# A graph network layer whose row gathers on GpSimd are paced by their own landings, with half the slots

### Which function is being tuned?

```python
def _L0_gnn_ref(h, edge_index, distances, fw1, fb1, fw2, fb2, pw, pb, mw1, mb1, mw2, mb2):
    ...
    src, dst = (edge_index[0], edge_index[1])          # 400,000 edges, dst sorted
    num_atoms = h.shape[0]                             # 12,500 nodes of 128 features
    width = CUTOFF / NUM_RBF * 0.5                     # CUTOFF 10, NUM_RBF 50
    centers = jnp.linspace(0.0, CUTOFF, NUM_RBF)
    rbf = jnp.exp(-(distances[:, None] - centers) ** 2 / (2.0 * width * width))
    cut = 0.5 * (jnp.cos(jnp.pi * distances / CUTOFF) + 1.0) * (distances <= CUTOFF).astype(h.dtype)
    W = (jax.nn.silu(rbf @ fw1 + fb1) @ fw2 + fb2) * cut[:, None]
    messages = (h[src] @ pw + pb) * W
    agg = jax.ops.segment_sum(messages, dst, num_segments=num_atoms)
    return h + (jax.nn.silu(agg @ mw1 + mb1) @ mw2 + mb2)
edge_index = jnp.stack([src, dst])
x = _layernorm(x + _L0_gnn_ref(x, edge_index, edge_weight, ...), axis=-1)
```

### What was edited?

The slots for gathered rows go from eight macros to four. The fourth gather of a macro reports to a semaphore of its own, and from the fifth macro on GpSimd waits, ahead of a macro's gathers, until the first three gathers of the macro before have landed. The turn of the second early macro moves on TensorE from ahead of the first layer to behind the second layer of macro 0, and its copy on ScalarE behind the first silu.

```diff
--- before.py
+++ after.py
@@ -53,7 +53,7 @@
 TABLE_SLOTS = TABLE_TILES * P
 FIRST_EMPTIED = P
 REST_EMPTIED = TABLE_TILES - FIRST_EMPTIED
-SLOT_MACROS = 8
+SLOT_MACROS = 4
 GATHERED_TILES = max(SLOT_MACROS * MACRO, 2 * UNIT)
 
 
@@ -404,6 +404,7 @@
         selected = sem("selected")
         dist_stored = sem("dist_stored")
 
+        last_gathered = [sem(f"last_gathered{i}") for i in range(SLOT_MACROS)]
         early_turned = sem("early_turned")
         early_t_ready = sem("early_t_ready")
         early_projected = sem("early_projected")
@@ -700,9 +701,13 @@
                     pool.wait_ge(proj_table, 1)
                 if m >= SLOT_MACROS:
                     pool.wait_ge(main.msg_ready, m - SLOT_MACROS + 1)
+                if m >= SLOT_MACROS:
+
+                    pool.wait_ge(main.gathered[(m - 1) % SLOT_MACROS], 16 * (MACRO - 1) * ((m - 1) // SLOT_MACROS + 1))
                 for t in range(MACRO):
                     gather_tile(src_tab[k % 2], c + t, MACRO * (m % SLOT_MACROS) + t,
-                                main.gathered[m % SLOT_MACROS], x if m < EARLY else proj)
+                                main.gathered[m % SLOT_MACROS] if t < MACRO - 1 else last_gathered[m % SLOT_MACROS],
+                                x if m < EARLY else proj)
 
             pool.wait_ge(outside_ready, 1)
             outside = pool.value_load(outside_i[0:1, 0:1], min_val=0, max_val=2 * P)
@@ -810,8 +815,7 @@
                 nc.scalar.activation(gathered[:, MACRO * m:MACRO * (m + 1), :].rearrange("p t f -> p (t f)"),
                                      ps_early[:, :], ACT.Copy).then_inc(early_ready, 1)
 
-            for m in range(EARLY):
-                early_turned_rows(m)
+            early_turned_rows(0)
             act.wait_ge(lanes_ready, 1)
             radial(main, 0, 0, 32)
             early_rows(0)
@@ -821,6 +825,7 @@
                     radial(main, unit, unit % 2, 32 * (unit // 2 + 1), min(MACRO, MACROS - MACRO * unit))
                 silu(main, m, m % 2)
                 if m + 1 < EARLY:
+                    early_turned_rows(m + 1)
                     early_rows(m + 1)
                 nodes(m)
             for m in range(MACROS, MACROS + 4):
@@ -1002,7 +1007,8 @@
                 if i == SLICES - 5:
                     turn_src(main, 0, GROUP_SIZES[0])
             def early_turn(m):
-                pe.wait_ge(main.gathered[m], 16 * MACRO)
+                pe.wait_ge(main.gathered[m], 16 * (MACRO - 1))
+                pe.wait_ge(last_gathered[m], 16)
                 if m >= 1:
                     pe.wait_ge(early_t_ready, m)
                 for t in range(MACRO):
@@ -1011,8 +1017,7 @@
                 last.then_inc(early_turned, 1)
 
             turn_rows(main, 0, GROUP_SIZES[0])
-            for m in range(EARLY):
-                early_turn(m)
+            early_turn(0)
             pe.wait_ge(weights_loaded, 16 * 8)
             pe.wait_ge(biases_ready, 1)
 
@@ -1047,6 +1052,7 @@
             for m in range(MACROS):
                 second_layer(main, m, m)
                 if m + 1 < EARLY:
+                    early_turn(m + 1)
                     early_project(m + 1)
                 if m >= 1:
                     sum_tiles(m - 1)
@@ -1367,6 +1373,9 @@
                 dve.wait_ge(p.w_ready, macro + 1)
                 if early:
                     dve.wait_ge(early_ready, macro + 1)
+                elif p is main:
+                    dve.wait_ge(p.gathered[slot], gathers // MACRO * (MACRO - 1))
+                    dve.wait_ge(last_gathered[slot], gathers // MACRO)
                 else:
                     dve.wait_ge(p.gathered[slot], gathers)
                 V.tensor_tensor(message[:, n % 2, :], ps_w[n % 2][:, :],
```

### What did one profiled run look like?

The page is one execution under the profiler, slowest core; times in us unless marked ns, Lnnn a source line. Parts: engine busy times, 40 slices in busy tenths (PEclk is TensorE's granted clock), DMA queues, the critical chain, the costliest instruction groups (busy, mean ns, idle before and its releaser), DMA issues.

```text
span 1015.6 us, 11714 instructions
## 1 busy us (share of the span) xinstructions
PE 661.9 (65%) x3617; PEld 566.7 (56%) x3617; DVE 554.1 (55%) x1897; ACT 346.4 (34%) x482; POOL 568.0 (56%) x634
## 2 busy tenths in 40 slices
PE   7753785454674577678717686784577668777883
PEld 6642774343564465566616575673466556666672
DVE  6751892334782353489516456892465444444574
ACT  7732432221232223333505242350233432451542
POOL 5276737375637666664565666627566566666600
PEclk9965788576787578777858886887678797788897
DMA  8863522321403232231223232112232132223221
GB/s 265 289 163 109 156 69 73 76 62 41 102 26 84 49 89 64 59 93 36 74 67 116 78 77 57 46 44 91 65 113 67 60 123 80 59 84 117 41 64 44
DMA packets 52596, 88.10 MB, mean 87 GB/s; under 512 B 11253, under 2 KB 28894, under 8 KB 52527
## 3 DMA queue, kind: packets, MB, share of 16 engines
q0 software_dynamic: 18768, 38.75, 15.3%
q1 hardware_dynamic: 33509, 48.40, 15.2%
q10 hardware_dynamic: 250, 0.13, 0.1%
HBM read 71.48 MB, written 15.75 MB: 86 GB/s over the span
## 4 chain that ended last, share of the span: by engine, by line
DVE 27%; another core or an unknown queue 27%; PE 19%; issue 14%; DMA 4%; ACT 4%; DVEq 2%; POOL 1%; SPq 1%; POOLq 0%
PE ps_sum L952 6%; DVE member L1363 5%; PE ps_w L940 5%; PE ps_h L931 4%; DVE agg L1388 4%; DVE near_dist L1204 3%; DVE near_ids L1205 2%; DVE ps_prepare L1201 2%; DMA dist_bc<-tile_dist 2%; DVE move L1203 2%; DVE message L1372 1%; PE ps_node L974 1%; PE ps_w L937 1%; DVEq L1378 1%
## 5 line engine op out<-in xcount | busy, mean ns | idle before, releaser
L672 POOL DMA_INDIRECT gathered<-proj_rows,src_tab x552 | 535.5, 970 | 302.8 <-issue 159.6
L952 PE MATMUL ps_sum<-member,message 128*128 128x64 f32 x1120 | 179.9, 315 | 214.4 <-DVE agg L1388 144.4
L952 PEld LDWEIGHTS ps_sum<-member,message 128*128 128x128 f32 x1120 | 169.2, 231 | 227.6 <-issue 164.3
L1372 DVE TENSOR_TENSOR message<-ps_w,gathered 128x512 f32<-128x512 f32 x140 | 96.5, 689 | 324.6 <-remote 224.3
L777 ACT ACTIVATE act_t<-ps_h 128x512 f32<-128x512 f32 x140 | 82.8, 595 | 461.2 <-remote 253.5
L940 PEld LDWEIGHTS ps_w<-fw_sb,act_t 128*128 128x128 f32 x1120 | 180.1, 228 | 31.2 <-issue 18.7
L931 PE MATMUL ps_h<-rbf,fw_halves 128*128 128x256 f32 x560 | 193.6, 479 | 1.3 <-issue 1.3
L940 PE MATMUL ps_w<-fw_sb,act_t 128*128 128x128 f32 x1120 | 177.8, 310 | 2.0 <-issue 1.9
L1363 DVE TENSOR_SCALAR member<-iota_f,dst_tab,cut_tab 128x64 f32<-128x64 f32 x560 | 162.2, 333 | 0.2 <-issue 0.2
L1388 DVE TENSOR_TENSOR agg<-agg,ps_sum 128x64 f32 x368 | 81.2, 221 | 92.5 <-remote 76.5
L931 PEld LDWEIGHTS ps_h<-rbf,fw_halves 128*128 128x128 f32 x560 | 119.6, 237 | 14.8 <-issue 1.6
(11 more groups left out here) (180 smaller groups left out, 575.3 us busy)
## 6 DMA issues: line engine op xcount, KB each, us to landing
dist_bc<-tile_dist SPq DMA_DIRECT2D x66, 204.0 KB
gathered<-proj_rows,src_tab POOLq DMA_INDIRECT x552
x_ring<-in_x SPq DMA_DIRECT2D x24, 256.0 KB, 5.4
proj_rows<-x_ring SPq DMA_DIRECT2D x24, 256.0 KB, 4.1
x_ring<-in_x SPq DMA_DIRECT2D x24, 250.0 KB
out_nodes<-x_ring SPq DMA_DIRECT2D x22, 250.0 KB
thirds<-slot_tables SPq DMA_DIRECT2D x4, 384.0 KB
slot_tables<-emptied SPq DMA_DIRECT2D x3, 436.0 KB
```

Source lines behind the costliest of these rows:

```text
L672: nc.gpsimd.indirect_dma_start(out=gathered[:, slot, :], out_offset=None, in_=rows, in_offset=bass.IndirectOffsetOnAxis(ap=table[:, c:c + ...
L952: last = nc.tensor.matmul(ps_sum[:, at:at + WINDOW], message[:, m % 2, t * P:(t + 1) * P], member[:, m % 2, t, :], start=(t % n == 0), sto ...
L1372: V.tensor_tensor(message[:, n % 2, :], ps_w[n % 2][:, :], gathered[:, MACRO * slot:MACRO * (slot + 1), :].rearrange("p t f -> p (t f)"), ...
```

### How long did it take before?

| what | value |
|---|---|
| median of 3 runs | 1018.43 us (1017.21 to 1022.27) |
| profiled execution | 1017.88 us |
| its span | 1015.6 us |
| PE, PEld busy | 661.9 us (65%), 566.7 us (56%) |
| DVE, ACT busy | 554.1 us (55%), 346.4 us (34%) |
| POOL busy | 568.0 us (56%) |
| mean granted TensorE clock | 0.777 of full speed |
| chain that ended last | DVE 27%, another core or an unknown queue 27%, PE 19%, issue 14% |

### What did the forecast say?

From 63 to 964 us GpSimd and VectorE together were taken to pace the kernel. The sum was 1018 - 73 - 63 + 55 = 937 us, with perhaps 10 us off for a shorter tail; expected 925 us, 865 to 1025 us.

### What happened to the run time?

Change in run time: +3.5%.

The changed kernel takes 1058.01 us in the median of 10 runs (1052.27 to 1064.74), the kernel before 1021.76 us (1017.21 to 1026.43) in the same rounds: a ratio of 1.0352, 95% interval 1.0318 to 1.0385. The forecast was 925 us, 865 to 1025 us.

A forecast was written before the change was run, and what follows sets the result against it.

The forecast's parts named there:

- the size of the rest: GpSimd's wait ahead of a macro's gathers for landed ones: 0.1 us expected, 0.4 us allowed, 55 us in all.
- one scatter whose waiting load started 2.64 us after it: Scatter at 306.37 us, load at 309.01 us; taken as landing time for a macro's third gather, landing at 5.16 us.
- The strongest way to lose: Gathers under load land some 2 us later; rest over 2 us in each of 138 macros, about 1110 us; slower 0.19.
- The scatters' waits: Five scatters on GpSimd waiting for VectorE to compact edges; all 73.3 us should vanish with four slots.
- The long stalls of VectorE: VectorE's 224.3 us ahead of the message, releaser unnamed; claimed to look like a consequence of GpSimd's run ahead.
- the run that the forecast read: GpSimd issuing 28 gathers without pause, 153.44 to 188.55 us, while VectorE stands; the message goes on at 193.01 us.
- GpSimd's wait on full slots: GpSimd waiting for VectorE's message with eight slots full, 126.6 us; half supposed to go, 63 us in the sum.
- The shorter tail: Stretch behind the last gather; claimed it may give 10 us.
- Moving the second early macro: Frees TensorE and ScalarE some 4 us sooner at the start, little of it on the path.

### Why was the prediction wrong?

**Main cause: the rest.** With the wait for the last macro's landings taken away, and everything else of the change kept, the kernel took 973.1 us, 0.9418 of the kernel before in the same rounds, where the whole change takes 1.0352 of it. The rest turns a gain of 5.8% into a loss of 3.5%. GpSimd rested 262 us in all over the bare 0.30 us ahead of a gather, while the waits that stood between the macros before the change came to 193 us: 134.5 us ahead of a macro's first gather (for full slots in the main) and 58.7 us of scatters that waited for compacted edges. The rest also took the place of waits on full slots, which come to 148 us over the bare gaps when it is taken away; so its net price is less than 262 us. By the two ratios it is 0.0934 of the time before, some 95 us (an estimate), against a forecast of 55 us.

**The step that failed** was the size of the rest: "0.1 us of rest, I allow 0.4 us, or 55 us in all". It was worked out from one scatter whose waiting load started 2.64 us after it, as if every gather landed like that. The rest measured 262 us. Two things were missing:
- In the 79 macros with a short rest the landing was about as forecast, 2.4 us behind the start of the third gather in the median, just when the fourth is through. But from the end of the wait to the next gather 0.70 us passed. These rests came to 77.0 us, 53 us over the bare gaps: alone the whole allowance.
- In 57 macros the rest was long, in 51 of them behind a landing of the third gather that came 5.7 us after its start in the median, with transfers of SyncE moving in 49 of the 57. These rests came to 225.7 us, 208 us over the bare gaps. One sample from a calm moment stood in for all 138 macros.

That other transfers lengthen these rests is shown for about half of the time in them: with the broadcasts of distances cut to a thirteenth of their rows, the waits of GpSimd on landings fell from 271.9 to 131.3 us.

The Trainium skill, in "DMA: Bandwidth & Descriptors", section "Issuing engines are not separate DMA queues", says that transfers started by different engines end up on the same 16 DMA engines and interleave. The fall of these waits agrees with it, though no run here shows the sharing itself.

**The strongest way to lose was named, and happened.** The forecast said that the kernel ends slower if gathers under load land some 2 us later than that scatter, and gave 1110 us. On average the rest was 302.7 / 136 = 2.2 us, and the time 1058 us. It had been given 19%. Among the macros the profile before says little of landing times, since with a deep run ahead no engine waits on a gather there. But it does hold late landings elsewhere, and they spoke for this outcome. In its chain (start us, us, what) the first scatter and the last gather of rows of `x` take over 5 us to land:

```profile
34.67 5.54 DMA slot_tables<-pairs,address_i
...
62.02 6.96 DMA gathered<-in_x,src_tab
```

Between the macros, of the four scatters behind which SyncE's load waits, three had it start 2.6 us after them, and the one at 152.13 us 4.6 us after it (156.76 us). The 2.64 us that the forecast used was the calm end of what the trace showed.

**What was right.** The scatters' waits went, except that one of the five (14.6 us) stands ahead of the first macro and had been counted in: about 58 us rather than 73. The long stalls of VectorE did hang on the eight slots: four slots alone, in the kernel before, took 974.65 us, a ratio of 0.9407; VectorE's longest wait for a releaser that the profile can't name (unnamed, from here on) fell from 28.8 to 8.6 us and their sum from 224.3 to 153.8 us. All seven unnamed waits of over 10 us ahead of a message lay in or just behind runs of 24 to 32 gathers without a pause, five of them behind one of the four scatters for which GpSimd had stood. In the run that the forecast read, VectorE stood idle ahead of its message from 175.77 us on, so for the later part of the 35 us and not all of it. Whether the gain comes from the shorter runs or from the scatters that no longer wait was not tested apart, as four slots take away both.

**What was oversized beside it.** The forecast sum without the price of the rest was 1018 - 73 - 63 = 882 us, where 0.9407 of 1018 us is 958 us, so this half was too hopeful as well: GpSimd's wait on full slots did not halve, it rose from 126.6 to 154.2 us with the rest taken away and to 174.4 us with the slots alone. The shorter tail, put at 10 us, was 9 us with the rest taken away. With the rest at its forecast price the kernel would have come to some 1013 us (958 + 55, an estimate), within the range; it was the rest that took it out.

**Why fewer unnamed stalls did not pay under the rest.** They fell to 16.3 us, but VectorE then waited 410.5 us for landings. The rest keeps GpSimd just one macro ahead in the median, against seven before and three with the rest taken away. So each late landing reaches VectorE at once, where a store of gathered macros used to cover it. More slots cannot repair that: with eight slots and the rest the kernel still took 1.0242 of the time before.

**It is the place of the wait, not its being there.** With the same wait put on the macro before the last, GpSimd lost 11.0 us to it and the kernel took 969.55 us, as fast as with none. The gathers kept up when more were on the way; so the rest did not wait for want of throughput but for each macro's own latency, one after the other.

**Moving the second early macro** counted for nothing measurable: with it put back and the rest in place the ratio was 1.0291 (1.0211 to 1.0372), against 1.0352 (1.0318 to 1.0385).

**Open.** Why VectorE's unnamed waits come about is not known. Their releaser can be told from the semaphore records of the traces: all 33 in the kernel before end when the semaphore rises that only TensorE's last product of `ps_w` raises, 7.3 us in the median after the profile lets that product end (the profile's ends of products are modelled). So TensorE's signal comes late; whether the product itself or only its signal is held up, and by what, the traces don't say. The long ones go when GpSimd's run of gathers gets shorter, and nearly all of them when it rests in every macro.

### What carries over to other kernels?

A wait of an issuing engine on its own latest transfers puts their latency, and the restart behind it, into every turn of the loop; if the number of transfers under way has to be limited, wait on older ones, or limit it by the slots. Price such a wait from the latest landings that the trace holds, wherever some engine waited for one, and not from one in a calm moment; where it holds none under load, say that the term is unknown and give it the odds of an unknown. A ring that is shorter can be faster: here four slots in place of eight brought 6%, and with them went the scatters' waits and the longest stalls of other engines.

### What did the runs show of the hardware?

- From the end of a wait of GpSimd on a gather's landing to its next gather 0.70 us passed in 126 of the 136 macros, and from the landing itself 0.74 us or more; after a message of VectorE that it waited for, in the kernel before, it was 0.27 us (the message that starts at 122.31 us takes 0.69 us, the gather starts at 123.27 us); behind a wait already met, only the usual 0.30 us.
- A gather of 128 rows landed 2.46 us after its start in a quiet stretch and 5.54 us after it beside a broadcast. The Trainium skill, in "DMA: Bandwidth & Descriptors", section "Anatomy of one DMA — SWDGE (gpsimd) path", gives a fixed cost of some 2.0 us for a transfer issued by GpSimd. The quiet landing is 0.46 us above that, with 0.95 us of the 2.46 us being the gather's own time on GpSimd; the landing beside a broadcast is over twice as long, so in this case that cost is no constant.
- Runs of 24 to 32 gathers without a pause went along with stalls of 10 to 28.8 us on VectorE in the kernel before. With four slots no stall of this kind on the message was over 9.1 us, in the three kernels without the rest or with the older wait. Their runs were mostly of 12 gathers, but two of 24 came with the rest taken away, behind which no such stall was over 8.3 us, so the length of the run alone does not make the stall.
- The signal of a TensorE product reached VectorE 7.3 us in the median after the product's end by the profile, in those waits of the kernel before that the profile gives no releaser for (the ends of products are modelled).
